# Nine and a half tables looked up by matmul become thirteen, and the first weight matrix is laid out for one load

### What is the reference?

```python
e = jnp.stack([tbl_f[ids[:, f]] for f in range(27)], axis=1)   # 512 x 27 x 128
dot = jnp.einsum('bnd,bmd->bnm', e, e)                         # 27 x 27 per example
z = dot.reshape(512, 27 * 27)[:, tri_indices]                  # the 351 pairs i < j
h = jnp.concatenate([z, dense_ctx], axis=1)                    # 512 x 367
h = jnp.maximum(h @ W_top1 + b_top1, 0.0)                      # 367 -> 512
h = jnp.maximum(h @ W_top2 + b_top2, 0.0)                      # 512 -> 256
y = h @ W_top3                                                 # 256 -> 1
```

### What does the change do?

Thirteen tables are looked up for all four tiles: the nine of 1,000 rows and four of 1,250 rows (the one that was split and three others), in the order `LOOKED_UP_TABLES`. `NK` is 13, every lookup has 512 columns, and 14 features are gathered, 56 gathers in groups of 4, 4, 4 and 2. Eleven groups of transposes stand among the lookups (tiles 0 and 1 and three groups of tile 2), so `STEPS` keeps the last group of tile 2 and all of tile 3. `emb` becomes a ring of three tiles, for which POOL waits for tile 0's transposes before tile 3's gathers; `hi`, `lo`, `onehot` grow to ten chunks. W1 comes from the host in its padded layout (128 x 2048) in one transfer, and ACT's zeroing goes.

```diff
-FIRST_GATHERED = [f for f in range(27) if f not in (3, 4, 6, 7, 8, 11, 12, 15, 20, 21)]
-LOOKED_UP = [*range(len(FIRST_GATHERED) + 1, 27), len(FIRST_GATHERED)]
-LAST_LOOKED_UP_TILES = 2
+LOOKED_UP_TABLES = [4, 6, 3, 7, 8, 5, 11, 12, 9, 15, 20, 10, 21]
+LOOKED_UP = [*range(27 - len(LOOKED_UP_TABLES), 27)]
...
+    EMB_RING = 3
+    LAG = 2
...
-        emb = sb("emb", [P, TILES, sum(map(len, FGROUPS)), D])
+        emb = sb("emb", [P, EMB_RING, sum(map(len, FGROUPS)), D])
...
+        ORDER = [(t, g) for t in range(TILES) for g in range(NFG)]
         def tr(t, groups):
-            return [("transposes", t, g) for g in groups] if t < TILES else []
+            return [("transposes", t, g) for g in groups if (t, g) in ORDER[NK - LAG:]]
...
-        IN_LOOKUPS = [(0, g) for g in range(NFG)] + [(1, g) for g in range(NK - 2 - NFG)]
+        IN_LOOKUPS = ORDER[:NK - LAG]
...
-            sp.wait_ge(w1_zeroed, 1)
-            row = 0
-            for j in range(1, FEATS):
...
-                sp.dma_start(w1_sb[at:at + j, a if a < MOVED_SLOTS else a - MOVED_SLOTS, :],
-                             W1[row:row + j, :]).then_inc(w1_loaded, 16)
...
+            sp.dma_start(w1_sb[:, :, :], W1.rearrange("p (a n) -> p a n", a=K_SLOTS)).then_inc(w1_loaded, 16)
...
+                    if t >= EMB_RING:
+                        pool.wait_ge(transposed, tr_index(t - EMB_RING, g) + 1)
...
-            nc.scalar.copy(w1_sb.rearrange("p a (n c) -> p (a n) c", c=P),
-                           blank[:, :].unsqueeze(1).broadcast_to([P, K_SLOTS * H1C, P])).then_inc(w1_zeroed, 1)
```

More of the change, by code:

```diff
@@ L34 @@
 QUADS = P // QUAD
-FIRST_GATHERED = [f for f in range(27) if f not in (3, 4, 6, 7, 8, 11, 12, 15, 20, 21)]
-PLACES = FIRST_GATHERED + [3, 4, 6, 7, 8, 11, 12, 15, 20, 21]
-LOOKED_UP = [*range(len(FIRST_GATHERED) + 1, 27), len(FIRST_GATHERED)]
-LAST_LOOKED_UP_TILES = 2
+LOOKED_UP_TABLES = [4, 6, 3, 7, 8, 5, 11, 12, 9, 15, 20, 10, 21]
+PLACES = [f for f in range(27) if f not in LOOKED_UP_TABLES] + LOOKED_UP_TABLES
+LOOKED_UP = [*range(27 - len(LOOKED_UP_TABLES), 27)]
 ROWS_K = 125
@@ L50, in runs, with laid_w1 @@
     return out
+SLOTS = 7
+MOVED_SLOTS = 3
+K_SLOTS = SLOTS - MOVED_SLOTS
+SHORT = QUADS * MOVED_SLOTS - 2
+GAP = QUAD - SHORT
+def laid_w1(W1, pair_rows):
+    n_out, CTX_ROWS = W1.shape[1], (W1.shape[0] - len(pair_rows)) // 2
+    laid = np.zeros((P, K_SLOTS, n_out), W1.dtype)
+    row = 0
+    for j in range(1, len(PLACES)):
+        a, q = divmod(j + 1, QUADS)
+        at = QUAD * q + (GAP if a < MOVED_SLOTS else 0)
+        laid[at:at + j, a if a < MOVED_SLOTS else a - MOVED_SLOTS] = W1[pair_rows[row:row + j]]
+        row += j
+    for q in range(2):
+        laid[QUAD * q + GAP:QUAD * q + GAP + CTX_ROWS, 0] = W1[row:row + CTX_ROWS]
+        row += CTX_ROWS
+    return laid.reshape(P, -1)
 def build_tower(nc, ids, ids_looked_up, dense_ctx_t, tables, W1, b1, W2, b2, W3, out):
@@ L76, in build_tower @@
     assert CTX_ROWS <= SHORT
-    split_feature = LOOKED_UP[-1]
-    gathered_features = [f for f in range(FEATS) if f not in LOOKED_UP] + [split_feature]
+    gathered_features = [f for f in range(FEATS) if f not in LOOKED_UP]
     FGROUPS = [gathered_features[n:n + 4] for n in range(0, len(gathered_features), 4)]
@@ L84, in group @@
     def group(t, g):
-        return [f for f in FGROUPS[g] if t < TILES - LAST_LOOKED_UP_TILES or f != split_feature]
+        return FGROUPS[g]
     def rows_gathered(t, g):
@@ L92, in build_tower @@
     NK = len(LOOKED_UP)
+    assert NFG == 4
     CHS = [tables[f].shape[0] // ROWS_K for f in LOOKED_UP]
[L94 to L99, removed]
+    SIZES = sorted(set(CHS))
     SPRAY = 120
+    EMB_RING = 3
     RING = 3
     EARLY = 2
+    LAG = 2
     WARM = 5
@@ L329, in _ @@
         def _(pool):
-            for n, ch in enumerate((CH, CHS[-1])):
+            for n, ch in enumerate(SIZES):
                 nc.gpsimd.iota(base_i[:, n:n + 1], pattern=[[0, 1]], base=0,
@@ L358, in transposes @@
                 for k in range(len(group(t, g))):
-                    last = nc.tensor.transpose(tr_ps[:, n % 2, k, :], emb[:, t, first + k, :], ident[:, :])
+                    last = nc.tensor.transpose(tr_ps[:, n % 2, k, :], emb[:, t % EMB_RING, first + k, :], ident[:, :])
                 last.then_inc(transposed, 1)
@@ L365, in spread_ids @@
                     pe.wait_ge(idrel_ready, k - 1)
-                nc.tensor.matmul(spread_ps(k), pick[:, k, :], id_rows_r[:, batch - COLS[k]:batch],
+                nc.tensor.matmul(spread_ps(k), pick[:, k, :], id_rows_r[:, :],
                                  start=True, stop=True).then_inc(ids_spread, 1)
@@ L389, in look_up @@
                             pe.wait_ge(lo_ready, parts_to(k) + n + 1)
-                    last = nc.tensor.matmul(acc[:, b, 0:COLS[k]], lo[0:ROWS_K, b, c, :], one_hot(k, c),
+                    last = nc.tensor.matmul(acc[:, b, 0:batch], lo[0:ROWS_K, b, c, :], one_hot(k, c),
                                             start=False, stop=(c == CHS[k] - 1))
@@ L473, in _ @@
             for k in range(NK):
-                if k >= 2:
-                    transposes(*IN_LOOKUPS[k - 2])
+                if k >= LAG:
+                    transposes(*IN_LOOKUPS[k - LAG])
                 look_up(k)
@@ L619, in _ @@
                 act.wait_ge(idrel_ready, k + 1)
-                nc.scalar.activation(near[0:ROWS_K, 0:COLS[k]], idrel[0:ROWS_K, b, 0:COLS[k]], ACT.Square,
+                nc.scalar.activation(near[0:ROWS_K, 0:batch], idrel[0:ROWS_K, b, 0:batch], ACT.Square,
                                      bias=chunk[0:ROWS_K, own(k)]).then_inc(near_ready, 1)
                 act.wait_ge(near_ready, k + 1)
-                nc.scalar.activation(one_hot(k, CHS[k] - 1), near[0:ROWS_K, 0:COLS[k]], ACT.Relu,
+                nc.scalar.activation(one_hot(k, CHS[k] - 1), near[0:ROWS_K, 0:batch], ACT.Relu,
                                      bias=1.0, scale=-1.0).then_inc(onehot_by_act, 1)
@@ L626, in _ @@
                     vectors(k - 1)
-                if k >= 3:
-                    transposes(*IN_LOOKUPS[k - 3])
-            transposes(*IN_LOOKUPS[NK - 3])
+                if k > LAG:
+                    transposes(*IN_LOOKUPS[k - LAG - 1])
+            transposes(*IN_LOOKUPS[NK - LAG - 1])
             vectors(NK - 1)
@@ L674 @@
         "ctx_t": ctx.reshape(P, tiles, -1).transpose(2, 1, 0),
-        "W1": inputs["W_top1"][pair_rows + list(range(len(pair_rows), inputs["W_top1"].shape[0]))],
+        "W1": laid_w1(inputs["W_top1"], pair_rows),
         "b1": inputs["b_top1"].reshape(-1, P).T,
```

63 lines of the change are left out of this document (26 added, 37 removed).

### What does the profiler show before the change?

How to read it: one execution, slowest core, us unless ns; L and a number is a source line. 1 busy time by engine, 2 the same in 40 slices (tenths; PEclk the granted TensorE clock), 3 DMA queues, 4 the chain that set the end, 5 groups by cost and what they waited for, 6 DMA issues and landing times.

```text
span 164.4 us, 2172 instructions
## 1 busy us (share of the span) xinstructions
PE 111.5 (68%) x718; PEld 100.1 (61%) x718; DVE 76.8 (47%) x245; ACT 74.7 (45%) x206; POOL 75.3 (46%) x79
## 2 busy tenths in 40 slices
PE   6799999696994700000002921399799999999994
PEld 5578888584784700000002921299699999999993
DVE  7997996949853000000000001648923872588121
ACT  6969889949480300000001000647722783387211
POOL 7777787877777777777777750000000000000000
PEclk9999999999997895555555555569999999999999
DMA  3997676458572112111111210000000000000000
GB/s 100 245 211 173 181 177 166 131 158 196 134 222 71 49 48 61 51 48 53 59 48 48 64 48 0 0 0 4 15 2 0 6 17 0 0 19 4 15 4 1
DMA packets 6152, 11.63 MB, mean 71 GB/s; under 512 B 2532, under 2 KB 3268, under 8 KB 6140
## 3 DMA queue, kind: packets, MB, share of 16 engines
q1 hardware_dynamic: 3880, 6.87, 15.9%
q0 software_dynamic: 2240, 4.59, 11.0%
q10 hardware_dynamic: 20, 0.02, 0.1%
HBM read 11.22 MB, written 0.00 MB: 68 GB/s over the span
## 4 chain that ended last, share of the span: by engine, by line
PE 40%; issue 30%; POOL 16%; DMA 6%; DVE 5%; SPq 1%; POOLq 0%
POOL emb L345 15%; PE gram_ps L412 15%; PE acc L427 7%; DVE pairs L505 5%; PE tr_ps L359 4%; DMA emb<-in_tbl,ids_sb 4%; PE acc L384 4%; PE acc L447 3%; PE acc L390 3%; PE gram_ps L427 2%; DMA pairs<-pairs 2%; SPq L317 1%; PE tr_ps L447 1%; POOL embT L337 1%; PE gram_ps L458 0%
## 5 line engine op out<-in xcount | busy, mean ns | idle before, releaser
L345 POOL DMA_INDIRECT emb<-in_tbl,ids_sb x70 | 73.2, 1045 | 21.2 <-issue 21.0
L412 PE MATMUL gram_ps<-embT 128*122 128x104 f32 x256 | 35.4, 297 | 40.7 <-issue 37.9
L412 PEld LDWEIGHTS gram_ps<-embT 128*122 128x122 f32 x256 | 33.6, 214 | 42.2 <-issue 38.4
L505 DVE COPY pairs<-gram_ps 26x56 f32<-26x56 f32 (+1 forms) x128 | 26.1, 204 | 10.2 <-PE gram_ps L412 8.4
L512 DVE COPY embT<-tr_ps 128x512 f32<-128x512 f32 (+2 forms) x10 | 6.3, 626 | 51.5 <-remote 49.0
L591 ACT COPY embT<-acc 128x512 f32<-128x512 f32 (+1 forms) x10 | 10.4, 1044 | 43.5 <-remote 37.1
L505 ACT COPY pairs<-gram_ps 26x56 f32<-26x56 f32 (+1 forms) x128 | 24.9, 195 | 8.6 <-PE gram_ps L412 6.7
L545 DVE TENSOR_SCALAR onehot<-idrel 125x512 fp32r<-125x512 f32 (+1 forms) x72 | 24.7, 411 | 6.8 <-ACT idrel L609 3.5
L384 PE MATMUL acc<-onehot,hi 125*128 125x512 f32 (+1 forms) x82 | 22.8, 428 | 1.0 <-ACT hi L617 1.0
L390 PE MATMUL acc<-onehot,lo 125*128 125x512 f32 (+1 forms) x82 | 19.7, 384 | 0.0
L384 PEld LDWEIGHTS acc<-onehot,hi 125*128 125x128 f32 x82 | 16.3, 218 | 4.3 <-ACT hi L617 1.7
(11 more groups left out here) (44 smaller groups left out, 58.8 us busy)
## 6 DMA issues: line engine op xcount, KB each, us to landing
table<-in_tbl SPq DMA_DIRECT2D x8, 480.0 KB
emb<-in_tbl,ids_sb POOLq DMA_INDIRECT x70
table<-in_tbl SPq DMA_DIRECT2D x1, 600.0 KB
w_sb<-in_W SPq DMA_DIRECT2D x1, 512.0 KB
table<-in_tbl SPq DMA_DIRECT2D x2, 240.0 KB
pairs<-pairs SPq DMA_DIRECT2D x16, 15.0 KB
table<-in_tbl SPq DMA_DIRECT2D x8, 20.0 KB
pairs<-in_ctx_t SPq DMA_DIRECT2D x8, 4.0 KB
```

Of the source, the lines that this page charges most:

```text
L345: pool.indirect_dma_start(emb[:, t, gathered_features.index(f), :], None, tables[f], bass.IndirectOffsetOnAxis(ids_sb[:, t, f:f + 1], 0),) ...
L412: last = nc.tensor.matmul(gram_ps[0:ROWS, u % 2, g, 0:WIDTH], vectors[:, QUAD * p0:QUAD * p0 + ROWS], embT[:, t, p0:p0 + SG, 1:FEATS], sta ...
L505: last = copy(pairs[QUAD * q:QUAD * q + FEATS - 1, t % 2, a:SLOTS, c0:c0 + UNITG], src.rearrange("r g a -> r a g"))
```

### How fast was the old version?

| | |
|---|---|
| runs | 166.24, 168.3, 177.57 us; median 168.3 |
| profiled execution | 166.24 us; span 164.4 us |
| busy PE / PEld | 111.5 / 100.1 us (68% / 61% of the span) |
| busy DVE / ACT / POOL | 76.8 / 74.7 / 75.3 us |
| gathers | 70 on POOL |

### What was expected?

PE's late credits, probably kept going by gathers, were taken to bound the kernel until the pair products. G 95 + last part 59.2 = 154.2 of span, with 1.84 added 156 us; range 129 to 167, leaving out the slower case.

### Did it help?

Faster: a run takes 13.3% less time than it did.

The changed kernel takes 145.15 us (median of 12 runs) against 171.99 for the kernel before in the same comparison; the ratio is 0.867, with a 95% interval of 0.858 to 0.876. The forecast was 156, the range 129 to 167. The profiled execution took 145.16 us for a span of 143.3. Ten of the twelve runs took 142.6 to 148.4 us and two 167.8 and 171.7; before, the twelve took 164.8 to 181.8. By the profiles the slow spell doesn't begin at the same moment in each run, and the ratios compare only the runs within 1.5% of a kernel's fastest.

A forecast was written before the change was run, and what follows sets the result against it.

The forecast's parts named there:

- slow spell: Stretch in which PE's finished matmuls are credited late, 1.40 us each; before the change from 48.6 to 103.4 us.
- The bound: PE's late credits make the hole, not waits for gathered rows; gathers are the best guess for what keeps it going.
- The rival on the slower side: Spell lasts as long as before, to 103.4, not following the gathers; time 172 us (169 to 174), chance 0.20.
- where the spell falls: Spell from 48.6 as before, at lookup 8's last four matmuls, to 85.5; 26 matmuls credited at 1.40 us.
- G: Time at which lookups and spell let the pair products start; taken as 95 us, from 92.5 to 98.
- the forecast alone: The likeliest case without the rivals, chance 0.40: 156 us, 152 to 160.
- The nearest rival: Spell needs the loads to have ended and starts near 60; G 89, time 150 us, chance 0.10.
- a start by count: Spell starts once PE has done 187 matmuls, at 46.0 in the changed kernel; G 97.5, time 159 us.
- Start and lookups: Longer `pick` delays the first lookup 0.6 us; wide rounds take 5.28 us; lookups end at 67.2.
- W1: One load behind three more tables, starting at about 53: nothing gained, nothing to pay.
- Gathers: POOL's 56th gather ends at 79.4 us with the spell, some 82 without; POOL's new wait costs nothing.
- Last part: From G to the span's end 59.2 us: 58.4, less 1.8 for warm PE, less 1.0 for transposes, plus 3.6.

The follow-up runs named there:

- three of the experiments: Changed kernel with loads that go on (163.5 us), with W1, W2 and the contexts held back (157.3 us), and with gathers one by one (164.8 us).
- the run that began at lookup 2: Changed kernel with 18 loads of 240 KB more behind the contexts: median 163.5 us, ratio 0.871; this profiled run took 181.8 us.

### Why was the prediction right or wrong?

*The bound.* Right: the hole was PE's late credit and not a wait for rows, its end goes with the last gather, and so 14 gathers fewer shorten it. The rival on the slower side, a spell that lasts as before whatever the gathers do, is refuted by half the gathers and by 28 more.

*The failed step* is where the spell falls, "From 48.6, as before". It began at 59, with lookup 10 done instead of lookup 8. So two lookups more ran at full pace, and the spell had 23 us of gathers left instead of 31. The price in it was off too: between the copies of lookups 10, 11 and 12 lie 4.5 and 7.2 us, where 25 to 35 had been announced behind the first late copy, and unit 0's 16 pair products, from 74.82 to 85.01, took 0.64 us each and not 1.40. G was 74.82 in name, but the first two units sat in the spell. Reckoned from unit 2, the forecast was 95 + 3.6 = 98.6 and the profile shows 86.79, 11.8 less; from there to the end it was 55.6 and is 56.5, 0.9 more. 156 - 11.8 + 0.9 = 145.1, the time that was measured. It lies outside the 152 to 160 that I had given for the forecast alone; the range holds it only because it was widened for the rivals.

*The nearest rival* was the later spell (from 60, 150 us, given 0.10). Its place was right and its reason wrong: loads that ended don't bring the spell on. What I had was one onset in one trace; I took it for a property of the kernel. It isn't: the changed kernel and three of the experiments, all alike up to there, have it at lookups 10, 2, 3 and 1, and with 28 gathers more all 13 lookups were on time.

*By count.* PE had issued 187 matmuls at the onset before, 243 in the changed kernel (until 59.2), and 74 in the run that began at lookup 2 (until 21.6). The spell doesn't start at a count. The Trainium skill (NOTIFIC — the notification-queue block, section 7.1 Overflow: three behaviours, one of which stalls the engine) says that a full queue of records can hold the producing engine back. The 159 us that I set beside the sum from a start by count isn't borne out, and whether such a queue is what drains slowly during gathers no run here shows.

*Start and lookups.* The 0.6 us for a longer `pick` didn't appear. The lookups ended at 69.7, 2.5 us later than the 67.2 forecast without a spell. PE had waited for gathered rows, 1.70 us at 45.20 and 0.26 at 54.98, which I had not counted; the rest lies in the spell. *W1*: right, nothing to pay and nothing gained. *Gathers*: the 56th ended at 82.2; 79.4 was forecast with a spell from 48.6, and 82 without. *Last part*: 0.9 us off, but in part by luck. I had taken off 1.8 us for a PE that comes warm, and it came at a low clock again: its first 29 products from 86.79 on took 5.43 us, where 32 took 5.41 before. So the other terms together came out some 0.9 us shorter than counted.

*Not settled:* what starts the spell in a given run, why it came later in the changed kernel's profile than in that of the kernel before, and through which resource gathers hold PE up. Every run on record has a recorded span beside its time, so no run here shows whether gathers hold PE up when nothing is recorded.

### What carries over to other kernels?

Compare the end of a group of matmuls with the start of the copy that waits for it: a gap that no instruction fills is a cost of its own, whatever the busy shares say. Indirect gathers that follow one another closely can hold TensorE up even if nobody waits for their rows, so a gather costs up to its own time on PE's path. Moving tables from gathers to lookups paid here up to 14 tables, where the gathers end 5 us behind the lookups (80.2 and 75.1); beyond that is open. An onset seen in one trace is one sample: price a stall by what ends it, and give its start a range.

### What did the runs show of the hardware?

- PE falls behind while dense gathers run: 28 that nobody needed cost 36 us. Full pace is back 4.6 to 6.1 us after the last one in the two main profiles.
- It took dense gathers (1.25 us apart). With one in flight at a time (3.5 us apart) PE came back into step and stayed there, and so it did beside plain DMAs of POOL, 0.6 us apart. The rows' size (128 or 512 bytes) made no difference that shows.
- Dense gathers aren't enough: in the changed kernel PE ran beside them until 59 us in step. In the profiles here a lag of 3.4 us or more only grew until the gathers ended or thinned out; one of 2.6 us, at lookup 1 of the run with plain DMAs, was made up by lookup 3, and lookup 10's 2.8 us in the changed kernel were down to 1.0 at lookup 11.
